# Graph attention: each unit runs transposes before score, and VectorE copies the block before it masks

**Profile.** How to read it: one execution, slowest core, us unless ns; L and a number is a source line. 1 busy time by engine, 2 the same in 40 slices (tenths; PEclk the granted TensorE clock), 3 DMA queues, 4 the chain that set the end, 5 groups by cost and what they waited for, 6 DMA issues and landing times.

```text
span 1289.2 us, 36935 instructions
## 1 busy us (share of the span) xinstructions
PE 1217.3 (94%) x12672; PEld 672.0 (52%) x12672; DVE 1074.5 (83%) x2346; ACT 1035.8 (80%) x1793; POOL 713.8 (55%) x651
## 2 busy tenths in 40 slices
PE   6799999999899998999989999899998999999987
PEld 4445555555455554555545555455554555555544
DVE  5798888988789887998879978799787997888885
ACT  3788788888788886888878888788887888887885
POOL 3667455664547644576455754557445674454543
PEclk9899999999999998999999999999999999999999
DMA  7441224313143131432315222243123322224101
GB/s 227 150 107 34 67 67 107 92 35 87 48 108 91 46 88 36 113 86 60 75 39 133 79 51 75 57 111 91 34 75 89 100 71 54 63 64 111 42 2 50
DMA packets 70338, 100.34 MB, mean 78 GB/s; under 512 B 10496, under 2 KB 36352, under 8 KB 70144
## 3 DMA queue, kind: packets, MB, share of 16 engines
q1 hardware_dynamic: 70144, 97.82, 29.0%
HBM read 22.28 MB, written 8.39 MB: 24 GB/s over the span
## 4 chain that ended last, share of the span: by engine, by line
PE 88%; DVE 6%; issue 4%; SPq 1%; DMA 1%; DVEq 0%; ACT 0%; ACTq 0%
PE block_t L397 24%; PE scores L385 21%; PE parts L413 20%; PE prep L337 10%; PE prep L344 5%; PE prep L361 5%; DVE ring L533 3%; PE prep L350 2%; DVE probs_t L547 2%; SPq L234 1%; PE prep L331 1%; DMA k<-ring 0%; PE block_t L361 0%; PE block_t L337 0%; DVE rowmin L533 0%
## 5 line engine op out<-in xcount | busy, mean ns | idle before, releaser
L690 POOL TENSOR_SCALAR ring<-ring,rowinv 128x1024 f32<-128x1024 f32 x512 | 574.6, 1124 | 541.0 <-DVE rowinv L539 528.5
L533 DVE CUSTOM_DVE_ANT_0 ring<-scores,mask 128x1024 f32<-128x1024 f32 x512 | 625.1, 1221 | 178.1 <-PE scores L385 168.3
L626 ACT ACTIVATE ring<-ring,rowmin 128x1024 f32<-128x1024 f32 x512 | 590.0, 1152 | 92.9 <-DVE rowmin L533 81.9
L385 PE MATMUL scores<-k,q 128*128 128x512 f32 x1024 | 417.4, 489 | 21.4 <-issue 18.0
L397 PEld LDWEIGHTS block_t<-ident,ring 64*128 64x128 f32 x8192 | 303.2, 140 | 232.2 <-issue 232.2
L635 ACT COPY probs_t<-block_t 128x512 f32<-128x512 f32 x512 | 300.0, 586 | 135.3 <-PE block_t L397 134.5
L397 PE MATMUL block_t<-ident,ring 64*128 64x64 f32 x8192 | 367.1, 229 | 36.0 <-DVE probs_t L547 29.3
L547 DVE COPY probs_t<-block_t 128x512 f32<-128x512 f32 x512 | 351.2, 686 | 3.9 <-PE block_t L397 3.8
L385 PEld LDWEIGHTS scores<-k,q 128*128 128x128 f32 x1024 | 169.4, 191 | 268.3 <-DVE rowmin L533 140.9
L413 PE MATMUL parts<-probs_t,v 128*32 128x512 f32 x2048 | 276.5, 613 | 0.8 <-DVE probs_t L547 0.8
L626 ACT ACTIVATION_READ_ACCUMULATOR ring<-ring,rowmin 128x1 f32 x512 | 96.2, 188 | 0.0
(11 more groups left out here) (55 smaller groups left out, 426.8 us busy)
## 6 DMA issues: line engine op xcount, KB each, us to landing
q<-split SPq DMA_DIRECT2D x248, 128.0 KB, 2.7
k<-split SPq DMA_DIRECT2D x240, 128.0 KB, 2.7
xh<-in_x_dram SPq DMA_DIRECT2D x32, 256.0 KB, 4.1
res<-in_x_dram SPq DMA_DIRECT2D x32, 256.0 KB, 3.0
out_dram<-res SPq DMA_DIRECT2D x32, 256.0 KB, 2.1
mask<-in_adj_dram SPq DMA_DIRECT2D x8, 512.0 KB, 6.8
k<-ring SPq DMA_DIRECT2D x16, 128.0 KB, 2.8
q<-ring SPq DMA_DIRECT2D x8, 128.0 KB, 2.8
```

Source lines behind the costliest of these rows:

```text
L385: mm = pe.matmul(scores[u % 2][:, n * QH:(n + 1) * QH], q4[half][:, j, qt * P:(qt + 1) * P], k4[g][:, j, n * QH:(n + 1) * QH], start=True, ...
L533: dve.tensor_tensor_reduce(ring[:, slot, :], scores[u % 2][:, :], mask[:, half * QT + qt, :], 1.0, 3.4e38, ALU.add, ALU.min, rowmin[:, slo ...
L626: act.activation(ring[:, slot, :], ring[:, slot, :], ACT.Exp, bias=rowmin[:, slot:slot + 1], scale=-1.0, accum_out=rowsum[:, slot:slot + 1 ...
L690: pool.tensor_scalar(ring[:, slot, :], ring[:, slot, :], rowinv[:, slot:slot + 1], 1.0, ALU.mult, ALU.mult).then_inc(probs_ready, 1)
```

**Old kernel.**

| | us |
|---|---|
| median of 3 runs | 1294.08 (1292.72 to 1296.72) |
| the profiled execution, its time | 1290.98 |
| its span | 1289.2 |
| TensorE (PE) matmuls busy | 1217.3 (94%) |
| VectorE (DVE) busy | 1074.5 (83%) |
| ScalarE (ACT) busy | 1035.8 (80%) |
| GpSimd (POOL) busy | 713.8 (55%) |
| granted TensorE clock, mean | 0.988 |

**Reference program.**

```python
h = jnp.maximum(_layernorm(x, axis=-1), 0.0)          # x: (8, 1024, 256) f32
q = (h @ Wq + bq).reshape(b, n, 8, 32)                # 8 heads of 32
k = (h @ Wk + bk).reshape(b, n, 8, 32)
v = (h @ Wv + bv).reshape(b, n, 8, 32)
scores = jnp.einsum('bqhd,bkhd->bhqk', q, k) / jnp.sqrt(32.)
scores = scores + (1.0 - adj)[None, None, :, :] * -1000000000.0
attn = jax.nn.softmax(scores, axis=-1)
out = jnp.einsum('bhqk,bkhd->bqhd', attn, v).reshape(b, n, d)
return x + out @ Wo + bo
```

**Patch.** TensorE now runs the transposes of s ahead of the score of s+5. VectorE copies the block of s ahead of the mask of s+5. The exponential of a unit, and the reciprocal of its sum, come one unit later in the orders of ScalarE and VectorE. Scores are still computed with 128 rows.

```diff
@@ TensorE, batch
                 for s in range(U):
+                    transposes(b, s)
                     if s + AHEAD < U:
                         score(b, s + AHEAD)
                     elif not last:
                         score(b + 1, s + AHEAD - U)
-                    transposes(b, s)
                     if s % QT in (0, 2):
@@ VectorE
-            invert_sum(0, AHEAD - 2)
...
+                    take_block(b, s)
                     if s + AHEAD < U:
                         mask_and_min(b, s + AHEAD)
                     elif not last:
                         mask_and_min(b + 1, s + AHEAD - U)
-                    take_block(b, s)
-                    if s + AHEAD - 1 < U:
-                        invert_sum(b, s + AHEAD - 1)
+                    if s + AHEAD - 2 < U:
+                        invert_sum(b, s + AHEAD - 2)
                     elif not last:
-                        invert_sum(b + 1, s + AHEAD - 1 - U)
+                        invert_sum(b + 1, s + AHEAD - 2 - U)
@@ ScalarE
-            for u in range(AHEAD):
+            for u in range(AHEAD - 1):
                 exponential(0, u)
...
                     take_block(b, s)
-                    if s + AHEAD < U:
-                        exponential(b, s + AHEAD)
+                    if s + AHEAD - 1 < U:
+                        exponential(b, s + AHEAD - 1)
                     elif not last:
-                        exponential(b + 1, s + AHEAD - U)
+                        exponential(b + 1, s + AHEAD - 1 - U)
```

**After the run.** Faster: a run takes 0.51% less time than it did.

The changed kernel took 1283.73 us (median of 5 runs, 1283.11 to 1286.69) where the kernel before took 1292.72 us (1291.68 to 1296.72): a ratio of 0.9949, 95% interval 0.9933 to 0.9965. It is faster by 0.5%, about 7 us by the ratio and 9 us by the medians; 22 us had been forecast. (The two medians alone have the ratio 0.9930, just outside the interval. Beside the later runs the kernel before took 1290.64 and 1291.41 us, which fits the smaller gain.) The profiled execution took 1286.69 us, the slowest of the five, with a span of 1284.9 us; the two profiled spans differ by 4.3 us only.

What follows compares the result with a forecast made beforehand. TensorE was taken to bound the kernel almost everywhere, busy 1217.3 of 1289.2 us, with only idle time to win. Some 22 of 29.3 us of waits for VectorE's copy come back: 1294 - 22 = 1272 us, range 1256 to 1294.

Steps and rivals of the forecast that it cites:

- the waits for VectorE's copy go: TensorE before transposes: 39 waits of 0.75 us on VectorE's copy, 29.3 us in all; some 22 us expected back.
- the 1.45 us estimated: Short unit after a long one: can shrink from 2.2 towards 1.45 us, as the copy of s needs only its transposes.
- the later exponential and reciprocal still leave GpSimd more than a unit before the transposes: GpSimd ahead of the transposes: more than a unit of lead remains despite the later exponential and reciprocal; no cost given.
- the cost of new neighbours: TensorE's new neighbours overlap less well: 0.07 us a unit over 512 units, 36 us, ending at 1308 us; slower given 0.10.

**Why the prediction was wrong.**

**Direction and range held, size did not.** Forecast were 22 us less, 1272 us, within 1256 to 1294; measured were 1283.73 us, a ratio of 0.9949. The new order of VectorE (copy of the block, then mask) did what was forecast and won 25.6 us in the traces. But the whole fell by only 7 to 9 us, because the same change cost 12.3 us of lost overlap on TensorE and 6.5 us of waits for GpSimd. Neither is in the sum. That the time stayed within the range is owed to its width; the sum has no term that led there. (A unit is 128 queries of one head; a batch has 64, and the pieces are the projections and `attend`, the product with v.)

**Right: the waits for VectorE's copy go.** They were put at 29.3 us, of which 22 would come back. They fell to 4.8 us, 24.5 us less. Short units (score and transposes, no piece) went from 2.29 to 1.62 us, near the 1.45 us estimated. TensorE's new order is not needed for this: with its old order put back these waits stayed at 4.7 us. (Four of the 39 waits, 6.4 us, stand in the first 65 us, where 4.4 us of waits for GpSimd came in their place.) The whole came to 25.6 us, as units with a single piece gained too.

**Wrong: "the later exponential and reciprocal still leave GpSimd more than a unit before the transposes".** That holds in an ordinary unit: in the fourth batch the median time from a unit's divide on GpSimd to its transposes was 2.6 us after the change (5.8 before), with a unit of 2.3 us. At unit 33 it was only 2.25 us before the change. At unit 32 of a batch GpSimd has its layer-norm piece (two times 1.22 us) and the bias piece (two times 1.28 us) one unit apart, and it needs the lead that the change took. The interval from the transposes of 32 to those of 33 went from 2.30 to 3.24 us in seven of eight batches, 6.5 us in all. With the reciprocal alone put back by one unit the interval was 2.30 us again, and the kernel took 1275.24 us, ratio 0.9881. With the reciprocal left late and the bias piece moved eight units on it took 1275.8 us, ratio 0.988. So two different edits give back 8 us by the medians. The only interval that both shorten past the first units and away from the turns is this one; the earlier reciprocal also takes 0.77 us from unit 25 of the first batch. This is the largest single step of the shortfall that whole times show.

**Wrong: the cost of new neighbours stood as a rival with 36 us and not in the sum.** It is real and smaller: 0.2 us, only in units with both `attend` and a projection, 12.3 us in all. The traces show a pattern: a change of tile shape costs. The shapes: transposes are 64\*128, scores and projections 128\*128, `attend` 128\*32. By the chain of waits, a score right behind a projection took 0.47 us and behind `attend` 0.66; a projection right behind a score took 0.86 us, and behind `attend` or transposes 1.06. Count the changes of shape in one round. Transposes, `attend`, projection, score have three; transposes, score, `attend`, projection have four. With a projection alone there are two in both orders, and with `attend` alone three; those units lost nothing. Nor did unit 36, whose second piece is itself 128\*32: 3.16 us before and after. The weight loads agree: a projection's weights begin to load 0.23 us ahead of its first matmul behind a score, and together with it behind `attend` (load and matmul at 582.76 and 582.99 us, and both at 606.02 us). The Trainium skill, TensorEngine Tiling (Array Packing), section Key Properties, says that changing the tiling mode drains TensorE; the 0.2 us per change agrees with that. With projection and `attend` exchanged in four units, those units went back from 3.36 to 3.16 us, and the ratio from 0.9949 to 0.9923. The gain per unit is shown by the trace; in the whole time the intervals overlap. With this exchange and the earlier reciprocal together, both losses are gone from the trace (away from the turns 12.7 us less, against 7.0 and 5.5 for each alone), but the ratio, 0.9869, is only 0.0012 below that of the earlier reciprocal alone.

**Open.** Around the turn of a batch the change cost 2.3 us by the one pair of traces (78.9 to 81.2 us over eight batches). At the turn after 655 us TensorE stood idle for 3.77 us in the kernel after, put down to GpSimd, and for 3.49 us before, put down to nothing the profile shows; behind that idle time the granted clock was 0.50 (1.2 GHz in place of 2.4) in all three stretches of 2 us from 659 to 665 us after, and in one, from 663 to 665 us, before, with 0.71 in the one ahead of it. Sums of these three units lay between 77.0 and 81.2 us over all the kernels run, so this is a spread that the other terms must be seen against. The clock belongs to it: the profiled execution of the changed kernel had a mean granted clock of 0.984, its other four 0.985 to 0.988, and that of the kernel before 0.988. Why the clock falls for longer behind some turns than behind others stays open.

**What to carry to other kernels.**

When an order is changed to remove a wait, count three things besides the wait: the changes of tile shape per round of TensorE, the lead of every other engine at its busiest unit (not at an ordinary one), and what else reads a shared PSUM bank. A per-unit table of intervals, before against after, finds such losses at once, while busy and idle totals of an engine mix them.

**What the runs showed of the hardware that was not expected.**

- TensorE's "busy" grew by 14.4 us for the same matmuls. Part of that is the lost overlap at changes of tile shape: 0.47 against 0.66 us for a score, 0.86 against 1.06 us for a projection, with no idle time recorded in either case. Part may be the lower granted clock of that execution, 0.984 against 0.988; the two were not separated.
- The weights of a projection began to load 0.23 us ahead of its first matmul behind a score, which has the same tile shape, and together with it behind `attend`, which has another.
- Moving a projection 1 us earlier, ahead of `attend`, cost 0.66 us in one unit of a batch (3.39 to 4.05), since `prep` has one PSUM bank and VectorE reads it last in its round.
